# A graph-attention layer on one core: the last steps of the softmax in parts with ScalarE's copies back, and the projections' weights loaded all at once into q's space

## What was changed

The 16 weight blocks get a place of their own, in the half of q's space that the low parts of q fill later. For layer 0 they are loaded while the edges are indexed; q's space is therefore set aside ahead of the indexing, whose masks and one comparison lie in it too, and one of its tiles takes the place of another. The ternary weights' first loads no longer wait for the splits. For layer 1 the loads stay in the projection, but none waits for a split, and each block has a semaphore. In the softmax the two steps that raise the maxima and the subtraction go part by part, staggered, and ScalarE copies the turned parts back between its exponentials, where VectorE copied them before.

```diff
...
@@ -372,12 +372,13 @@
         seg = m.sb("seg", [P, RUN])
-        diff = m.sb("diff", [P, RUN])
-        masks = m.sb("masks", [P, MASKS], BF16)
+        diff = spread
+        masks = T["q_space"][:, 0:MASKS // 2].bitcast(BF16)
+        w_in = m.sem("w_in")
         masked, masks_out = m.sem("masked"), m.sem("masks_out")
         ends = m.sb("ends", [P, 2, CH])
         endv = m.sb("endv", [H, 2 * CH])
-        neq = m.sb("neq", [H, 2 * CH, 2 * CH])
+        neq = T["q_space"][0:H, MASKS:MASKS + 4 * CH * CH].rearrange("p (a b) -> p a b", a=2 * CH)
         psb = m.ps("psb", [P, NT])
@@ -428,12 +429,18 @@
 
+                for i in range(4 * KC):
+                    j, k = divmod(i, KC)
+                    sp.dma_start(T["w_rows"][:, i, :], a[f"L0_gnn_W{names[j]}"][0, k * P:(k + 1) * P, :]
+                                 ).then_inc(w_in, 16)
+
                 sp.wait_ge(kept_rows, len(blocks))
                 for b, n in blocks:
                     sp.dma_start(T["local_rows"][b * P:b * P + n, :], local_rows[0:n, b, :]).then_inc(rows_out, 16)
                 sp.wait_ge(masked, 1)
-                sp.dma_start(T["mask_rows"], masks[:]).then_inc(masks_out, 16)
+                sp.dma_start(T["mask_rows"], masks).then_inc(masks_out, 16)
                 sp.wait_ge(rows_out, 16 * len(blocks))
+                sp.wait_ge(w_in, 16 * 4 * KC)
                 sp.wait_ge(masks_out, 16)
@@ -553,10 +560,10 @@
                 c.wait()
-                c.then(vec.tensor_tensor(neq[:], endv[:].unsqueeze(2).to_broadcast([H, 2 * CH, 2 * CH]),
+                c.then(vec.tensor_tensor(neq, endv[:].unsqueeze(2).to_broadcast([H, 2 * CH, 2 * CH]),
                                          endv[:].unsqueeze(1).to_broadcast([H, 2 * CH, 2 * CH]), ALU.not_equal))
                 c.wait()
-                c.then(vec.tensor_scalar(T["linked"][:], neq[:], NEG, None, ALU.mult))
+                c.then(vec.tensor_scalar(T["linked"][:], neq, NEG, None, ALU.mult))
                 c.wait()
...
@@ -665,13 +670,6 @@
                 for j, n in enumerate(names):
-                    for k in range(KC):
-                        i = j * KC + k
-                        if i >= RAW:
-
-                            sp.wait_ge(w_lows, i + 1 - RAW)
-                        sp.dma_start(raw[:, i % RAW, :], a[f"L0_gnn_W{n}"][layer, k * P:(k + 1) * P, :]
-                                     ).then_inc(w_in[i % RAW], 16)
                     sp.dma_start(bias[:, j], a[f"L0_gnn_b{n}"][layer, :].partition_broadcast(P)).then_inc(bias_in, 16)
@@ -697,7 +695,6 @@
 
-                sp.wait_ge(w_lows, 4 * KC)
                 for u in units(1):
@@ -803,8 +800,7 @@
                 for i in range(4 * KC):
-                    act.wait_ge(w_in[i % RAW], i // RAW * 16 + 16)
-                    act.copy(w[:, 0, i, :], raw[:, i % RAW, :]).then_inc(w_highs, 1)
+                    act.copy(w[:, 0, i, :], T["w_rows"][:, i, :]).then_inc(w_highs, 1)
                     if i == KC - 1:
@@ -883,7 +879,7 @@
                     vec.wait_ge(w_highs, i + 1)
-                    vec.tensor_tensor(w[:, 1, i, :], raw[:, i % RAW, :], w[:, 0, i, :].bitcast(F32),
+                    vec.tensor_tensor(w[:, 1, i, :], T["w_rows"][:, i, :], w[:, 0, i, :].bitcast(F32),
                                       ALU.subtract).then_inc(w_lows, 1)
...
@@ -967,7 +961,7 @@
         psP = [m.ps(f"psP{i}", [P, C]) for i in range(4)]
-        w_in = [m.sem(f"w_in{i}") for i in range(RAW)]
+        w_in = [m.sem(f"w_in{i}") for i in range(4 * KC)]
         bias_in = m.sem("bias_in")
@@ -993,11 +987,8 @@
                         i = j * KC + k
-                        if i >= RAW:
-
-                            sp.wait_ge(w_lows, i + 1 - RAW)
-                        sp.dma_start(raw[:, i % RAW, :], a[f"L0_gnn_W{n}"][layer, k * P:(k + 1) * P, :]
-                                     ).then_inc(w_in[i % RAW], 16)
+                        sp.dma_start(T["w_rows"][:, i, :], a[f"L0_gnn_W{n}"][layer, k * P:(k + 1) * P, :]
+                                     ).then_inc(w_in[i], 16)
                     sp.dma_start(bias[:, j], a[f"L0_gnn_b{n}"][layer, :].partition_broadcast(P)).then_inc(bias_in, 16)
@@ -1048,8 +1039,8 @@
                 for i in range(4 * KC):
-                    act.wait_ge(w_in[i % RAW], i // RAW * 16 + 16)
-                    act.copy(w[:, 0, i, :], raw[:, i % RAW, :]).then_inc(w_highs, 1)
+                    act.wait_ge(w_in[i], 16)
+                    act.copy(w[:, 0, i, :], T["w_rows"][:, i, :]).then_inc(w_highs, 1)
                     if i == KC - 1:
...
@@ -1197,8 +1188,8 @@
         rows_in = [m.sem(f"rows_in{half}") for half in range(2)]
-        started, spread, hotT_ready, queried, multiplied, reduced, distant, padded = (
-            m.sem(x) for x in ("started", "spread", "hotT_ready", "queried", "multiplied", "reduced", "distant", "padded"))
+        started, lifted, topped, spread, hotT_ready, queried, multiplied, reduced, distant, padded = (
+            m.sem(x) for x in ("started", "lifted", "topped", "spread", "hotT_ready", "queried", "multiplied", "reduced", "distant", "padded"))
         nearby, turned, in_rows, steps, ends_done, ends_in, best_done, best_out, ready, exped, returned, stored = (
@@ -1331,19 +1322,19 @@
                 c.wait()
-                c.then(vec.scalar_tensor_tensor(out=top, in0=first, scalar=shared[:, 0:1], in1=top,
-                                                op0=ALU.add, op1=ALU.max))
-                c.wait()
-                c.then(vec.scalar_tensor_tensor(out=top, in0=last, scalar=shared[:, 1:2], in1=top,
-                                                op0=ALU.add, op1=ALU.max))
-                c.wait()
-                for n, (g, k) in enumerate(parts):
-                    s = slice(g * P, (g + k) * P)
-                    vec.tensor_tensor(rows[:, s], rows[:, s], top[:, s], ALU.subtract).then_inc(ready, 1)
-                for n, (g, k) in enumerate(parts):
-                    vec.wait_ge(returned, n + 1)
-                    vec.tensor_copy(by_g[:, g:g + k], pst[n % 2][:, 0:k, :].rearrange("p k (c h) -> p k c h", c=CH)
-                                    ).then_inc(stored, 1)
+                at = [slice(g * P, (g + k) * P) for g, k in parts]
+                for n in range(len(parts) + 2):
+                    if n < len(parts):
+                        vec.scalar_tensor_tensor(out=top[:, at[n]], in0=first[:, at[n]], scalar=shared[:, 0:1],
+                                                 in1=top[:, at[n]], op0=ALU.add, op1=ALU.max).then_inc(lifted, 1)
+                    if 1 <= n <= len(parts):
+                        vec.wait_ge(lifted, n)
+                        vec.scalar_tensor_tensor(out=top[:, at[n - 1]], in0=last[:, at[n - 1]], scalar=shared[:, 1:2],
+                                                 in1=top[:, at[n - 1]], op0=ALU.add, op1=ALU.max).then_inc(topped, 1)
+                    if n >= 2:
+                        vec.wait_ge(topped, n - 1)
+                        vec.tensor_tensor(rows[:, at[n - 2]], rows[:, at[n - 2]], top[:, at[n - 2]], ALU.subtract
+                                          ).then_inc(ready, 1)
                 vec.wait_ge(stored, len(parts))
@@ -1395,10 +1386,17 @@
                              ).then_inc(nearby, 1)
-                for n, (g, k) in enumerate(parts):
-                    act.wait_ge(ready, n + 1)
-                    act.activation(rows[:, g * P:(g + k) * P], rows[:, g * P:(g + k) * P], ACT.Exp,
-                                   scale=float(D) ** -0.5).then_inc(exped, 1)
+                for n in range(len(parts) + 1):
+                    if n < len(parts):
+                        g, k = parts[n]
+                        act.wait_ge(ready, n + 1)
+                        act.activation(rows[:, g * P:(g + k) * P], rows[:, g * P:(g + k) * P], ACT.Exp,
+                                       scale=float(D) ** -0.5).then_inc(exped, 1)
+                    if n:
+                        g, k = parts[n - 1]
+                        act.wait_ge(returned, n)
+                        act.copy(by_g[:, g:g + k], pst[(n - 1) % 2][:, 0:k, :].rearrange("p k (c h) -> p k c h", c=CH)
+                                 ).then_inc(stored, 1)
                 act.wait_ge(blank, 1)
@@ -2482,16 +2480,18 @@
             order_edges(nc, a, T, ordered)
-            index_edges(nc, a, T, ordered)
             for layer in range(LAYERS):
                 with ExitStack() as stack:
                     m = Memory(nc, stack, f"layer{layer}")
                     q_space = m.sb("q_space", [P, 2 * NT * C], F32R)
+                    T["q_space"] = q_space[:].bitcast(F32)
+                    T["w_rows"] = T["q_space"][:, NT * C:NT * C + 4 * KC * C].rearrange("p (i c) -> p i c", c=C)
                     T["q_parts"] = q_space[:].rearrange("p (k t c) -> p k t c", k=2, t=NT)
                     if layer:
                         combine_project(nc, a, T, agg_rows, xn, k, v, base)
```

(10 more changed lines are left out.)

## The program it belongs to

```python
N, E, H, D, C, L = (2500, 40000, 8, 64, 512, 2)
src, dst = (edge_index[0], edge_index[1])
for l in range(L):
    q = (x @ Wq[l] + bq[l]).reshape(N, H, D)
    k = (x @ Wk[l] + bk[l]).reshape(N, H, D)
    v = (x @ Wv[l] + bv[l]).reshape(N, H, D)
    a = (q[dst] * k[src]).sum(-1) * scale
    amax = jax.ops.segment_max(a, dst, num_segments=N)
    e = jnp.exp(a - amax[dst])
    denom = jax.ops.segment_sum(e, dst, num_segments=N)
    alpha = e / (denom[dst] + 1e-16)
    agg = jax.ops.segment_sum(alpha[:, :, None] * v[src], dst, num_segments=N).reshape(N, C)
    x = agg + (x @ Ws[l] + bs[l]) + enc
```

## Where the time went without the edit

| | |
|---|---|
| time, median of 3 | 3386.14 us (3384.03 to 3386.51) |
| the profiled execution's own time | 3403.18 us |
| its span in the profile | 3401.4 us |
| mean granted TensorE clock | 0.87 |
| TensorE matmul busy | 2660.2 us (78%) |
| VectorE busy | 2266.3 us (67%) |
| GpSimd busy | 1642.9 us (48%) |
| ScalarE busy | 829.6 us (24%) |
| DMA over the span | 524.38 MB, 154 GB/s |

### One profiled run, no edit

One profiled execution on the slowest core, in us unless ns is written; L12 is line 12 of the kernel. 1 busy time (PEld: TensorE's weight loads), 2 busy tenths in 40 slices (PEclk: granted clock), 3 DMA queues, 4 the chain that ended last, 5 costly groups with the idle time before them and its releaser, 6 DMA issues. The chain is left out here.

```text
span 3401.4 us, 43825 instructions
## 1 busy us (share of the span) xinstructions
PE 2660.2 (78%) x9872; PEld 1887.6 (55%) x9872; DVE 2266.3 (67%) x3504; ACT 829.6 (24%) x1638; POOL 1642.9 (48%) x1559
## 2 busy tenths in 40 slices
PE   2999787664877778997876658777776799969998
PEld 1788343333655556873443336555555577647776
DVE  5666688888766655446898887666547345476655
ACT  0454222221000011002222210000145323155544
POOL 0110667665566651106676656666514235344444
PEclk8999567776999998995667769999988899979999
DMA  1654666664566665436666646666642422261111
GB/s 58 211 197 171 196 195 198 193 191 124 161 194 198 198 184 180 139 115 200 193 199 194 193 116 173 192 194 193 183 168 99 136 99 99 85 198 38 37 37 36
DMA packets 215838, 524.38 MB, mean 154 GB/s; under 512 B 30652, under 2 KB 48424, under 8 KB 215238
## 3 DMA queue, kind: packets, MB, share of 16 engines
q0 software_dynamic: 100160, 328.28, 34.0%
q1 hardware_dynamic: 98182, 161.91, 14.2%
q10 hardware_dynamic: 17280, 31.63, 2.5%
HBM read 439.83 MB, written 81.88 MB: 153 GB/s over the span
## 5 line engine op out<-in xcount | busy, mean ns | idle before, releaser
L1488 PE MATMUL edge_psA<-layer_q_space 128*128 128x256 f32 (+1 forms) x2656 | 670.2, 400 | 200.0 <-DVE layer_q_space L1374 185.8
L1251 POOL DMA_INDIRECT edge_ring<-v_rows,edges_src x626 | 615.1, 983 | 370.6 <-DMA edge_ring<-v_rows,edges_src 197.3
L1251 POOL DMA_INDIRECT edge_ring<-k_rows,edges_src x626 | 591.5, 945 | 322.4 <-DMA edge_ring<-k_rows,edges_src 173.7
L1443 PE MATMUL edge_psQ<-layer_q_space,edge_hotT 128*128 x1328 | 575.3, 582 | 170.0 <-DVE layer_y_space L1296 132.6
L1488 PEld LDWEIGHTS edge_psA<-layer_q_space 128*128 128x128 f32 x2656 | 489.3, 193 | 380.7 <-issue 318.2
L1374 DVE TENSOR_TENSOR layer_q_space<-edge_ring,edge_psQ 128x512 f32<-128x512 f32 x664 | 434.6, 683 | 171.2 <-SPq L1219 168.0
L1443 PEld LDWEIGHTS edge_psQ<-layer_q_space,edge_hotT 128*128 128x128 f32 x1328 | 337.9, 279 | 373.2 <-issue 317.9
L1296 DVE TENSOR_TENSOR layer_y_space<-edge_psQ,edge_ring 128x512 f32<-128x512 f32 x664 | 423.7, 682 | 138.1 <-issue 52.1
L106 PE MATMUL proj_psP<-proj_w,proj_xT 128*128 128x512 f32 x1920 | 470.8, 403 | 12.6 <-DVE proj_w L886 5.5
L106 PEld LDWEIGHTS proj_psP<-proj_w,proj_xT 128*128 128x128 f32 x1920 | 361.8, 191 | 99.5 <-DVE proj_w L886 6.9
L1280 DVE TENSOR_REDUCE layer_scores<-layer_y_space 128x32 f32<-128x2048 f32 x166 | 377.6, 2275 | 0.1
(11 more groups left out here) (290 smaller groups left out, 2835.7 us busy)
## 6 DMA issues: line engine op xcount, KB each, us to landing
agg_rows<-layer_q_space ACTq DMA_DIRECT2D x40, 260.0 KB, 3.7
base_rows<-proj_enc SPq DMA_DIRECT2D x40, 256.0 KB, 2.0
k_rows<-proj_out ACTq DMA_DIRECT2D x40, 256.0 KB, 2.9
v_rows<-proj_out ACTq DMA_DIRECT2D x40, 256.0 KB, 2.5
edge_ring<-k_rows,edges_src POOLq DMA_INDIRECT x626, 3.7
edge_ring<-v_rows,edges_src POOLq DMA_INDIRECT x626, 3.7
ffn_downT<-down_rows SPq DMA_DIRECT2D x11, 512.0 KB, 10.2
proj_agg<-agg_rows SPq DMA_DIRECT2D x20, 260.0 KB, 3.0
```

What stands on the lines that cost most here:

```text
L1251: pool.indirect_dma_start(ring[:, (n + 1) % NB, :], None, rows, bass.IndirectOffsetOnAxis(ap=T["src"][:, t:t + 1], axis=0)).then_inc(lande ...
L1443: last = pe.matmul(psQ[i][:], hotT[j % 2][:, i * P:(i + 1) * P], one(qp[:, k, bass.ds(tiles[i], 1), :]), start=(k == 1), stop=(k == 0))
L1488: last = pe.matmul(psA[:, bass.ds(d % 2, 1), e, 0:hi - lo].rearrange("p o w -> p (o w)"), hot[:, s % R, :], wv[:, s % R, lo:hi], start=Fal ...
```

## On the chip

About level: a run takes 0.35% less time than it did.

The changed kernel takes 3371.96 us, the median of 7 executions (3369.17 to 3375.93), beside 3384.22 us (3381.23 to 3386.63) for the kernel before on the same chip. The ratio is 0.9965, with a 95% interval of 0.9953 to 0.9976: 12 us faster, with an interval of 8 to 16 us. The prediction was 3369 us, a gain of 17.

A forecast was written before the change was run, and what follows sets the result against it. The prediction took three short stages that keep TensorE waiting, both layers' weight splits held by loads and the softmax's whole passes, as the bound. 8.2 + 5 + 3.6 = 16.8 us saved gave 3369 us, range 3362 to 3378.

The forecast's parts named there:

- three terms: Layer 0's weight split 8.2 us, layer 1's 5 us, the softmax 3.6 us over both layers; sum 16.8 us.
- Layer 0, forecast 8.2 us: Layer 0's projection: splits bound by VectorE end near 94.1 us, tile 0 near 100.3 instead of 108.5.
- Layer 1, forecast 5 us: Layer 1's projection: loads issued back to back at 378 GB/s, last split near 1297.8 us instead of 1302.95.
- The softmax, forecast 1.8 us in each layer: Softmax's end: staggered parts and ScalarE's copies take 12.3 us instead of 14.1; 3.6 us in all.
- the gain is passed on: Softmax: GpSimd's gathers stand with the ring full until VectorE weights rows again, so the 1.8 us per layer carry on.
- The way to the other side: Indexing: 4 MB of loads and shared space delay edges and barriers, sixteen semaphores to clear; about 3394 us, slower given 0.03.

## Looking back

### Why the prediction was right in its direction and range, and too large in its sum

**The main cause.** The kernel became 12.3 us faster (interval 8 to 16) because the split of the projections' weights, VectorE's subtraction of each block's high part, no longer waits for a ring of four blocks. TensorE multiplies the rows in tiles of 128, counted from 0, and tile 1 can start when tile 0 has met all the split weights. Counted from each stage's first load, tile 1's products begin 26.7 us into layer 0's projection instead of 34.3, and 27.5 us into layer 1's instead of 31.6: 7.6 + 4.1 = 11.7 us. The weights' part alone, on the kernel before, measured a ratio of 0.9976 (0.9965 to 0.9986), 8 us of 3402. The softmax's part adds 1.1 us in each layer; alone it measured 0.9997 (0.9985 to 1.001). With 0.4 us lost at the indexing's end, the parts come to 13.5 us, inside the interval.

**Point by point.** The forecast took 16.8 us from three terms and subtracted them from 3386.14 us, the median of three executions; on all seven it is 3384.22. All three terms are gains, as it said, and each was too large in these two profiles.

- *Layer 0, forecast 8.2 us, measured 7.6.* The forecast let VectorE run sixteen splits at the pace of the kernel before, and TensorE start at the same moment as before. It did not ask what the weights' loads had been holding back. With them gone from the stage, the biases land before the splits, and GpSimd's two first additions, which had waited until 102.33 us, run from 83.36 us, beside the splits. Four splits then take 4.64 us instead of 2.49, and the first product starts 2.1 us later than it could. With GpSimd held until the splits are done, the four take 2.49 us, the first product comes 11.5 us into the stage instead of 13.6, and tile 1 at 25.2. The Trainium skill, on the page "SBUF — State Buffer" in the section "SBUF: two separate sides", says that a VectorE operation with two inputs in SBUF and a GpSimd operation that reads SBUF lock each other out for a whole instruction; the traces agree, as both operations are of that kind here, and the longest of the four splits took 1.76 us, against 0.69 without GpSimd.
- *That 7.6 came so near 8.2 is partly luck*, and TensorE's clock is where it lies. The forecast gave tile 0 14.3 us, the first product 5 of them at the low clock; it took 12.9 in the changed kernel, and this shorter tile hid most of the later start. The granted clock was 0.50 (1.2 GHz) from 87.98 to 91.00 us and 0.96 from 91 to 94, so the rise to 2.4 GHz came at about 91 us. In two other runs with this same stage it was 0.66 and 0.55 in that stretch, and tile 1 began 27.6 and 27.9 us into the stage, for a gain of 6.7 and 6.4 us: about a microsecond of the gain is the moment of that rise, and differs by execution. That the gain of this term holds clock as well as idle time, the forecast had right: before, the last twelve products of tile 0 ran at 0.50 behind 4.10 us of idling and took 5.49 us, where the twelve ahead of them had taken 3.06.
- *Layer 1, forecast 5 us, measured 4.1 at tile 1 and 3.0 at the last split.* That the bytes would be the limit once the ring was gone was right; their rate was mis-sized. The forecast moved 6.6 MB at 378 GB/s, the rate of the busiest stretch before. From 1265 to 1281 us the mean was 353 GB/s (291, 331, 398 and 393 in stretches of 4 us), behind 187 in the stage's first 2.8 us, and the last split ended 22.8 us into the stage and not 20.6. With the four biases moved behind the weights the last split ended at 20.3 us, which shows that bytes are the limit there; but VectorE then waited 1.50 us for the biases, and tile 1 gained only 0.6 us. So the loads in front of the last block set the split, and the loads behind it set the next step. The forecast passed the gain of the last split on to tile 1 unchanged; tile 1 gained 1.1 us more, 0.73 of them a wait for the last bias that is gone. Between two profiles on one other chip, with the ring and without it, tile 1 moved from 32.8 to 27.4 us, a gain of 5.4 where the forecast had 5, so this term too differs by execution.
- *The softmax, forecast 1.8 us in each layer, measured 1.1.* Staggered parts make the exponentials start 4.0 us after the first raise instead of 6.8, but each part of 512 columns costs VectorE 0.66 us where its share of a whole pass was 0.575. Its three steps took 10.4 us and not the 9.9 that the forecast gave them, and the tail behind them 2.6 and not 2.4. That the gain is passed on held in the main: GpSimd stood still with a full ring for 33.3 us until rows were weighted again, and its gathers resumed 0.9 us sooner.
- *The way to the other side*, that loading 4 MB during the indexing would delay it and undo the gain, did not come true: it cost 0.4 us between the masks' store and the next stage's first load, and that load was no later than before (74.42 us against 74.55). But it was not worth anything either. With layer 0's weights loaded in the projection itself, all at once, tile 1 began 25.2 us into the stage, 1.5 us earlier than with the loads in the indexing, since the biases then landed late enough to keep GpSimd out of the splits.

**What stays open.** The parts found in the stages (13.5 us) and the measured time (12.3) agree only within an interval of 8 us, and the two parts timed alone come to 1 and 8 us, each with an interval of some 4 us to either side. The kernel with GpSimd held took 3395.0 us and the one with layer 0's loads in the projection 3384.8, one execution each on a chip where the kernel before ran from 3390.3 to 3411.8 us: too few to say whether the 1.5 us reach the end. What makes the indexing's end 0.4 us longer is not shown either.

### What to carry to other kernels

Take a ring of few buffers away from a start-up stage before moving its loads to an earlier stage: here the ring was the cost, and the earlier loading brought nothing: tile 1 began 25.2 us into the stage with all loads in the projection, and 25.2 with the loads in the indexing and GpSimd held back. Whenever a load leaves a stage, list what lands sooner for it, and which engine that sets free in the middle of the critical one; price VectorE beside a GpSimd operation with what a run shows for both together. When all waits for buffers are gone, the bytes in front of the last block can be the next limit, as in layer 1 here, so order small loads by who needs them, and price a burst by its mean rate and not by its busiest stretch.

### What the runs showed of the hardware that was not expected

- A VectorE subtraction with two inputs in SBUF (128 x 512) took up to 1.76 us beside GpSimd's addition, and 0.69 us alone.
- After a pause, TensorE ran at a granted clock of 0.50 for its first products. In three executions of the same stage, TensorE without a gap from about 88 us on, the mean granted clock between 91 and 94 us was 0.96, 0.66 and 0.55.
- The loads at layer 1's start, 256 KB each from SyncE's queue, moved 187 GB/s in the stage's first 2.8 us, then 291 and 331 in stretches of 4 us, then 398. This was no steady climb: inside the stretch of 331 it was 399 up to 1270.74 us and 279 behind it, with the DMA engines' busy share at 1.04 in both. With the biases moved behind the weights the same two pieces moved 348 and 398 GB/s; why the rate dropped is not shown.
- The weighting of v's rows with its gathers of 256 KB by index, the same code in all kernels here, took 428.7 and 429.0 us in the two profiles whose executions took 3375 us, and 435.5 to 439.0 in the five that took 3385 to 3410 us. The difference is as large as the largest part of this change's gain. Four of these five ran on a chip where the kernel before takes 3402 us, and the fifth, of the kernel before, took 3403.18 us itself; the two short ones ran where that kernel takes 3384 to 3387. So the difference may belong to the chip; no run separates chip and execution.
